# Selective scan: the logarithm's error on ScalarE and TensorE, diagonal taps on ScalarE, two states per half on VectorE alone

**Trace summary.** One profiled execution on the slowest core, in us unless ns is written; L12 is line 12 of the kernel. 1 busy time (PEld: TensorE's weight loads), 2 busy tenths in 40 slices (PEclk: granted clock), 3 DMA queues, 4 the chain that ended last, 5 costly groups with the idle time before them and its releaser, 6 DMA issues. The chain is left out here.

```text
span 4210.3 us, 47286 instructions
## 1 busy us (share of the span) xinstructions
PE 3635.0 (86%) x15355; PEld 1743.4 (41%) x15355; DVE 2959.2 (70%) x4185; ACT 1801.8 (43%) x3009; POOL 1463.2 (35%) x1046
## 2 busy tenths in 40 slices
PE   6889865999999999898999879785876888689898
PEld 2333333555555555542333344333332333244454
DVE  3999988578777884457888266527667999834663
ACT  3655541222222221243777453327664655421244
POOL 1889854122211220063000100004436999800122
PEclk8999987999999999997999989896998999989999
DMA  3455441122233212266774110001005555412420
GB/s 104 128 149 141 128 136 54 49 85 69 80 100 100 80 32 72 114 152 97 78 78 47 53 60 0 3 9 64 0 0 141 139 137 138 131 39 70 79 55 22
DMA packets 249834, 338.37 MB, mean 80 GB/s; under 512 B 45602, under 2 KB 147522, under 8 KB 248036
## 3 DMA queue, kind: packets, MB, share of 16 engines
q1 hardware_dynamic: 249620, 335.70, 32.1%
HBM read 284.38 MB, written 53.35 MB: 80 GB/s over the span
## 5 line engine op out<-in xcount | busy, mean ns | idle before, releaser
L727 ACT ACTIVATE m_dA<-m_delta,m_a_neg 128x512 f32<-128x512 f32 x512 | 349.8, 690 | 411.1 <-DVE m_H_bank L806 344.2
L566 PE MATMUL m_y<-m_H,ident 128*128 128x512 f32 x512 | 283.3, 641 | 150.0 <-DVE m_H L823 149.6
L1913 DVE TENSOR_REDUCE a_core_minus_max<-a_core_a 128x1 f32<-128x512 f32 x512 | 317.1, 684 | 59.9 <-PE a_core_a L1739 59.9
L747 POOL TENSOR_TENSOR m_dB<-m_du,m_BC 128x1024 f32<-128x1024 f32 x128 | 302.0, 2360 | 123.0 <-DVE m_du L786 84.5
L736 POOL TENSOR_TENSOR m_H<-m_H,m_BC 128x512 f32<-128x512 f32 x240 | 306.7, 1278 | 95.8 <-DVE m_H L815 95.4
L747 POOL TENSOR_TENSOR XN<-m_du,m_BC 128x1024 f32<-128x1024 f32 x128 | 305.9, 2390 | 2.6 <-DMA m_BC<-bc_ready 2.6
L1865 ACT ACTIVATE X<-a_core_s 128x512 f32<-128x512 f32 x512 | 264.6, 603 | 95.3 <-PE a_core_s L1739 95.2
L1305 POOL TENSOR_TENSOR ctxT<-ctxT,f_scales 128x1024 f32<-128x1024 f32 x48 | 107.0, 2229 | 532.3 <-DVE ctxT L1130 532.3
L574 PE MATMUL m_y<-m_H,ident 128*128 128x512 f32 x512 | 268.4, 612 | 12.0 <-POOL m_H L736 11.9
L1265 ACT ACTIVATE XN<-f_g,f_power_back 128x512 f32<-128x512 f32 x128 | 88.0, 687 | 404.3 <-PE f_g L1202 404.3
L1371 DVE SCALAR_TENSOR_TENSOR XN<-f_u,f_power_back,XN 128x512 f32<-128x512 f32 x128 | 95.8, 748 | 227.9 <-PE f_u L1202 227.9
(11 more groups left out here) (416 smaller groups left out, 8461.5 us busy)
## 6 DMA issues: line engine op xcount, KB each, us to landing
m_BC<-bc_rows SPq DMA_DIRECT2D x224, 512.0 KB, 4.8
XN<-in_L_ffn_w_dram SPq DMA_DIRECT2D x72, 256.0 KB, 2.7
m_BC<-bc_ready SPq DMA_DIRECT2D x32, 512.0 KB, 4.8
ternary<-ctxT SPq DMA_DIRECT2D x96, 128.0 KB, 1.7
a_core_q<-a_q_parts SPq DMA_DIRECT2D x48, 256.0 KB, 12.8
a_core_k<-a_k_parts SPq DMA_DIRECT2D x48, 256.0 KB, 14.8
f_w_tern<-ternary SPq DMA_DIRECT2D x24, 512.0 KB, 6.0
f_core_q<-f_q_parts SPq DMA_DIRECT2D x24, 512.0 KB, 7.9
```

Of the source, the lines that this page charges most:

```text
L566: pe.matmul(ps_y[:, 0, :], ident[:], HD[n % NH], start=False, stop=True, skip_group_check=True).then_inc(s_ad, 1)
L727: act.activation(dA[:, i % NA, :], delta[b % 2][:, e, :], ACT.Exp, scale=a_neg[:, e, k % N:k % N + 1]).then_inc(s_dA, 1)
L747: pool.tensor_tensor(dB[n % ND][:], du[b % 2][:, h * EH:(h + 1) * EH, :], BC[n % NS][:, 0:1, :].broadcast_to([P, EH, L]), ALU.mult).then_i ...
L1913: dve.tensor_reduce(mx[u % 2][:, qt, h:h + 1], ps_a[:, at % NR, 0:n], AX.X, ALU.max, negate=True).then_inc(s_red, 1)
```

**Old kernel.**

- time, median of 3 runs (lowest to highest): 4210.7 us (4209.96 to 4212.67)
- the profiled execution: its time / its span: 4212.01 us / 4210.3 us
- busy over the span: TensorE, VectorE, ScalarE, GpSimd: 3635.0, 2959.2, 1801.8, 1463.2 us
- busy from 300 to 400 us (in `m0`): TensorE, VectorE, ScalarE, GpSimd: 87.17, 93.48, 53.50, 90.41 us
- busy from 3400 to 3500 us (in `m3`): TensorE, VectorE, ScalarE, GpSimd: 86.42, 93.49, 54.97, 90.42 us
- one decay row on ScalarE (128x512): 690 ns
- one Ln on ScalarE (128x1024); one table load: 1056 ns; 1283 ns
- GpSimd's product in `m3`: idle before it, waiting for VectorE's second scan: 41.7 us, 41.6 us

**Computes.**

```python
x = jnp.einsum('bld,ed->bel', in_proj)           # then a causal convolution with 4 taps
u = silu(conv(x) + conv_b)
x_dbl = jnp.einsum('bdl,ed->bel', u, x_proj_w)   # -> dt_low (16 rows), B (16), C (16)
dt = jax.nn.softplus(dt_proj(dt_low) + dt_proj_b)
def step(state, inp):                            # 512 steps in time
    d, b, c, u = inp
    dA = jnp.exp(d[..., None] * A)
    state = state * dA + (d * u)[..., None] * b[:, None, :]
    y = jnp.einsum('bdn,bn->bd', state, c)
    return (state, y)
y = (y + D * u) * silu(z)
```

**Patch.** State 9 of a half gives way to states 5 and 12 as those where VectorE multiplies both blocks. The error's two operations go from VectorE to ScalarE: t = e + 1, then t = 1 - t, and TensorE's sum has four terms, ln(1 + e) + e + (1 - (1 + e)) + relu(z). The logarithm of a batch is one activation of 128x2048, where it was two of 128x1024. The diagonals of the other layer's weights are made by ScalarE, those before the first loop stay on VectorE. The order of the small items in the 32 steps of a batch moves with it.

```diff
dA, ps_H = chip.ps(name + "_dA", [P, NA, L], F32, st), chip.ps(name + "_H_bank", [P, L], F32, st)
-        OWN = (9,)
+        OWN = (5, 12)
...
         s_dt, s_ab, s_e, s_ln = sem("dt"), sem("dt_abs"), sem("dt_exp"), sem("dt_ln")
-        s_c, s_err, s_sum, s_del, s_du = sem("dve_chain"), sem("log_error"), sem("summed"), sem("delta"), sem("du")
+        s_one, s_back, s_sum, s_del, s_du = sem("one_more"), sem("one_less"), sem("summed"), sem("delta"), sem("du")
...
         PROJECT, TURN, CONV, XDBL, STEP = (0, 1, 2, 3), (5, 6, 11, 12), (7, 8, 9, 10), 13, (16, 17, 18, 19)
-        SILU, EXP, LOG, ERROR, SUM = (10, 13), (21, 22), (22, 23), (22, 24), (23, 24, 26, 27)
-        LAG, TIMES_U, COPY_SUM = 3, 2, 4
+        SILU, EXP, ONE, BACK, LOG = (10, 13), (21, 22), (22, 23), (23, 24), 24
+        SUM, TIMES_U, COPY_SUM = (24, 25, 27, 28), (26, 27, 29, 30), (28, 29, 31, 31)
+        LAG = 3
...
                     pe.wait_ge(s_relu, b * EB + i + 1)
-                    pe.wait_ge(s_ln, 2 * b + i // EH + 1)
-                    pe.wait_ge(s_err, 2 * b + i // EH + 1)
-                    pe.matmul(out, ident[:], delta[b % 2][:, i, :], start=True, stop=False)
+                    pe.wait_ge(s_back, 2 * b + i // EH + 1)
+                    pe.wait_ge(s_ln, b + 1)
+                    pe.matmul(out, ident[:], xin[:, i, TAPS - 1:], start=True, stop=False)
                     pe.matmul(out, ident[:], du[b % 2][:, i, :], start=False, stop=False)
+                    pe.matmul(out, ident[:], delta[b % 2][:, i, :], start=False, stop=False)
...
             if given:
-                for sem_, count in ((s_xin, EB), (s_u, EB), (s_dblc, 1), (s_ab, EB), (s_relu, EB), (s_e, 2), (s_ln, 2), (s_del, EB)):
+                for sem_, count in ((s_xin, EB), (s_u, EB), (s_dblc, 1), (s_ab, EB), (s_relu, EB), (s_e, 2), (s_one, 2), (s_back, 2), (s_ln, 1), (s_del, EB)):
...
                 if b:
-                    act.wait_ge(s_err, 2 * b)
+                    act.wait_ge(s_sum, b * EB)
...
                 act.activation(xin[:, rows, TAPS - 1:], delta[b % 2][:, rows, :], ACT.Exp, scale=-1.0).then_inc(s_e, 1)
-            def log_part(b, h):
+            def one_more(b, h):
...
                 act.wait_ge(s_e, 2 * b + h + 1)
-                act.activation(delta[b % 2][:, rows, :], xin[:, rows, TAPS - 1:], ACT.Ln, bias=1.0).then_inc(s_ln, 1)
+                act.activation(du[b % 2][:, rows, :], xin[:, rows, TAPS - 1:], ACT.Identity, bias=1.0).then_inc(s_one, 1)
+
+            def one_less(b, h):
+                rows = slice(h * EH, (h + 1) * EH)
+                act.wait_ge(s_one, 2 * b + h + 1)
+                act.activation(du[b % 2][:, rows, :], du[b % 2][:, rows, :], ACT.Identity, scale=-1.0, bias=1.0).then_inc(s_back, 1)
+
+            def log_part(b):
+                act.wait_ge(s_e, 2 * (b + 1))
+                act.activation(delta[b % 2][:], xin[:, :, TAPS - 1:], ACT.Ln, bias=1.0).then_inc(s_ln, 1)
...
                 for h in range(2):
-                    log_part(0, h)
+                    one_more(0, h)
+                for h in range(2):
+                    one_less(0, h)
+                log_part(0)
...
                             exp_part(b + 1, EXP.index(k))
-                        if k in LOG:
-                            log_part(b + 1, LOG.index(k))
-                        if k - COPY_SUM in SUM:
-                            copy_sum(b + 1, SUM.index(k - COPY_SUM))
+                        if k in ONE:
+                            one_more(b + 1, ONE.index(k))
+                        if k in BACK:
+                            one_less(b + 1, BACK.index(k))
+                        if k == LOG:
+                            log_part(b + 1)
+                        for e in range(EB):
+                            if k == COPY_SUM[e]:
+                                copy_sum(b + 1, e)
+                    if (b, k) in DIAGONALS:
+                        act.wait_ge(nxt.s_small, nxt.SMALL)
+                        if then:
+                            act.wait_ge(s_conv, B * EB)
+                        e = DIAGONALS[b, k]
+                        for i in range(TAPS):
+                            act.activation(taps[:, e, i, :], ident[:], ACT.Copy, scale=nxt.small[:, e, i:i + 1]).then_inc(s_diag, 1)
...
         def _(dve):
-            ch = Chain(dve, s_c)
...
             if given:
-                for sem_, count in ((s_err, 2), (s_du, EB)):
-                    dve.sem_inc(sem_, count)
+                dve.sem_inc(s_du, EB)
...
             norm.moments(dve)
-
-            def log_error(b, h):
-                rows = slice(h * EH, (h + 1) * EH)
-                ex, t = xin[:, rows, TAPS - 1:], du[b % 2][:, rows, :]
-                dve.wait_ge(s_e, 2 * b + h + 1)
-                ch.step(dve.tensor_scalar(t, ex, 1.0, -1.0, ALU.add, ALU.add))
-                dve.tensor_tensor(t, ex, t, ALU.subtract).then_inc(s_err, 1)
...
             if not given:
-                for h in range(2):
-                    log_error(0, h)
...
                         norm.inverse(dve)
-                    if (b, k) in DIAGONALS:
-                        if then:
-                            dve.wait_ge(nxt.s_small, nxt.SMALL)
-                            dve.wait_ge(s_conv, B * EB)
-                        diagonals(DIAGONALS[b, k], nxt.small)
...
                     if b + 1 < NB:
-                        if k in ERROR:
-                            log_error(b + 1, ERROR.index(k))
-                        if k - TIMES_U in SUM:
-                            times_u(b + 1, SUM.index(k - TIMES_U))
+                        if k in TIMES_U:
+                            times_u(b + 1, TIMES_U.index(k))
```

**Predicted.** VectorE and GpSimd run nearly level; VectorE work removed shortens the step until GpSimd bounds it. 99 - 20 (ScalarE) - 5 (start) = about 74 us, less a few for own products' waits, so 70: 4140 us, range 4108 to 4172.

**Effect.** The edit saved 1.3% of the run time.

The changed kernel takes 4158.23 us (median of 4 runs, 4155.94 to 4161.42) beside 4211.68 us before: ratio 0.9872, 95% interval 0.986 to 0.9883, or 53 us less. The profiled execution's span is 4159.7 us, 50.6 us less than before.

A forecast was written before the change was run, and what follows sets the result against it.

The forecast's parts named there:

- 99 us off VectorE: Both selective-scan stages: VectorE's net relief, about 52 + 47 us, after about 7 us per stage for added products.
- the logarithm's error left VectorE: Both scan stages: removes 27.6 + 19.3 us from VectorE in the first, 24.4 + 13.4 in the second.
- GpSimd as the next bound: Scan stages: shorter VectorE work shortens the step until GpSimd bounds it, capping gains at some 64 and 50 us.
- The charge for ScalarE: Scan batches: new steps, diagonals and joint logarithm delay decay rows; 3 us for each of seven batches, about 20 us.
- The steps ahead of the first loop: Before the first loop: ScalarE's new steps cost 4 to 5 us.
- The diagonals: Late diagonals leave VectorE for ScalarE: 16.4 us removed in the first scan stage, 16.0 in the second.
- The own states: Scan stages: one more VectorE product per half, 5.5 us per stage, about 7 us with semaphore gaps.
- The strongest way to slower: Scan stages: ScalarE's queue starves scans beyond the relief, 15 us for each of seven batches, about 4222 us; slower 0.03.

**Why the prediction was right in its way and the gain 17 us too large.**

The forecast was 4140 us, 70 us gained, with a range of 4108 to 4172; measured were 4158.2 us and 53. It took 99 us off VectorE and gave back 20 for ScalarE, 5 for the start and a few for own products. In the profiled executions the scan steps lost 92.4 us of VectorE's work and got 39.0 us more of its idle time, and the start took 9.7 more, which is a gain of 43.7 of the 50.6 us there. The other 7.0 us came from stretches in which the two programs do the same work, so that much of the nearness is luck.

**The main cause: the logarithm's error left VectorE.** With this part alone, its joint logarithm and its order of items included, the kernel took 4161.9 us beside 4214.0 us of the kernel before, 52 us less, as much as the whole change. The forecast argued this way, that VectorE sets the step and work taken from it shortens it, and its sum of relieved busy time was nearly right: 99 us net forecast, 92.4 measured in the scan steps. The price was already in the profile: 52.0 + 32.7 us for 16 operations of each kind whose shortest cases are 0.68 and 1.22 us, because beside GpSimd's instructions they took up to 7.25 and 3.25 us. In a batch of the second stage the step with the first of them took 10.3 us, and 3.1 with the error gone and state 9 alone.

**GpSimd as the next bound: not reached, and close.** The forecast let GpSimd cap the gain at some 64 and 50 us per stage, and took the products moved from it for part of that. The stages gained 25.0 and 28.4 us, and GpSimd still waited 64.7 us for VectorE's scans in the changed kernel. With state 9 alone on VectorE, and eight products per stage back on GpSimd, the kernel took 4148.3 us, 10 us less, so the relief of GpSimd did not carry the gain. Of the scans' waits there only 9.2 us were for GpSimd, and 62.7 for ScalarE's decay rows: what kept the stages above GpSimd's limit was for the most part ScalarE. But the limit is near. In that kernel GpSimd executes for 435.2 of 464.4 us of the first stage's steps and 436.0 of 447.8 of the second's, so not all of the 62.7 us could be won.

**The charge for ScalarE, "3 us for each of seven batches, about 20 us": right at its place, and half of the whole.** The scans' waits for decay rows grew by 41.1 us, from 32.8 to 73.9. By the steps in the timelines, about 24 us of it lie in steps 20 to 26, where ScalarE's queue is the steps dt, two exponentials, four new operations and the joint logarithm between two table loads of 1.28 us: 2.53 us per batch at the scan behind the logarithm, which was forecast, and 5 us more in the batch where the 16 diagonals (0.40 us each) stand in the same steps. Another 3.8 us are in steps 3 to 6 of the batch where the second stage makes its diagonals. Another 14 us lie in steps 9 to 15, behind the SiLU, and no term stood for them: 31.7 us instead of 17.6. They come with the two own states, those for which VectorE multiplies both blocks. With state 9 alone they are 17.2 us (16.4 with the error's move alone), and with states 5 and 12 they are 30 to 34 us in all four kernels that had them, also with the error left on VectorE. About 6.8 us of them are TensorE's: in four of the seven batches its clock fell in the convolution ahead of the SiLU, and the scan waited 4.3 us instead of 2.6.

**The steps ahead of the first loop, "4 to 5 us": 9.7 measured, and 7.6 to 8.3 in the three other kernels that begin with the same instructions.** The new operations are 4 of it: the logarithm ends at 82.6 us instead of 78.6. The other part was missed: the joint logarithm holds back the first half's sum too, which had begun at 77.88 us, before the second half's logarithm was done, and TensorE's fourth term lengthens each sum. The first sum of the softplus and its product du took 2.0 us longer, at matmuls that took nearly twice as long as those of later sums, and the products du then come 3.43 us apart instead of 2.57, three times 0.86 us. Without ScalarE's two steps the first scan came 5.0 us earlier.

**The diagonals: right in sign.** With them back on VectorE the kernel took 4175.9 us, 18 us more; with state 9 alone they were worth 13.6 us (4161.9 and 4148.3). That is about half of their 32.4 us on VectorE before. Back there, in the changed kernel, they cost VectorE 26.0 us in the scan steps, and its idle time was 10.2 us less.

**The own states: a loss, and one that depends on what else is changed.** The forecast charged about 14 us for a second one per half. Between two kernels that differ in nothing else, both with the error moved and the diagonals on VectorE, it is 14.0 us (4175.9 and 4161.9), and 10 us with the diagonals on ScalarE. The 10 us are made up otherwise than forecast: 11.1 us of products and 14.5 us of waits behind the SiLU, less 9.1 us of waits for TensorE and some smaller ones. In the kernel before, with the error on VectorE, states 5 and 12 with the diagonals moved took 4194.7 us, 19 us less, of which the two batches with diagonals make 18.2: there the own states cost almost nothing.

The strongest way to slower, a starving of 15 us per batch by ScalarE's queue, named the right place at four times the size: the 24 us of steps 20 to 26 are about 3.4 for each of seven batches, and with all 41.1 us about 6.

Open: the stages between the two scans, which the change does not touch, took 5.2 us less in the profiled execution; in those of the five other kernels they took 1.4 to 6.2 us less (1.4 with the error left on VectorE). No run isolates why.

**What to carry to other kernels.**

Where two engines' operations hold each other up, the mean duration in the row is the price of the operation at that place, so compare it with the shortest case of the same row: a short operation far above it is worth moving to an engine that does not wait. An engine at half load is not a free place for it: count the longest stretch in which its queue makes nothing that the bound engine needs, against the buffers' lead. Test the parts of a combined change one by one, and on both sides, for here one part paid all, and another cost 10 to 14 us beside it and almost nothing without it. And set the busy time of the next engine against the stage: a wait for one engine is worth no more than the idle time that the other has left.

**What the runs showed of the hardware.**

VectorE's addition of two constants to a 128x1024 tile took 0.68 us at its shortest and 7.25 at its longest, and its scaling of a 128x128 tile 0.27 and 4.97; ScalarE's operations of the same kinds kept within 0.04 us (384 to 415 ns for a diagonal). The Trainium skill, page "SBUF — State Buffer", section "Who interferes with whom", has TensorE and ScalarE wait for no one there, and ScalarE's rows agree.

TensorE's clock lengthened waits. In the second batch of the second stage the second SiLU waits for its convolution; windows of the changed kernel (us, then busy us and instructions of TensorE, its weight loads, VectorE, ScalarE and GpSimd, then the granted clock, DMA share and GB/s):

```profile
3304.00:3307.00 3.00, 1.30 (x6) 0.47 (x4) 2.87 (x4) 1.23 (x2) 3.00 (x2) 1.00 0.86 216
3307.00:3309.50 2.50, 1.85 (x2) 0.84 (x3) 2.50 (x5) 0.83 (x2) 2.41 (x2) 0.63 0.39 129
3309.50:3314.00 4.50, 4.50 (x10) 2.00 (x9) 4.50 (x6) 2.44 (x4) 4.50 (x3) 0.82 0.49 156
```

and of the kernel with state 9 alone, around the same convolution:

```profile
3297.00:3300.00 3.00, 2.31 (x9) 0.95 (x8) 3.00 (x4) 1.37 (x2) 3.00 (x3) 1.00 0.59 162
3300.00:3303.00 3.00, 3.00 (x7) 1.35 (x8) 3.00 (x4) 0.96 (x3) 3.00 (x2) 1.00 0.48 162
```

After a stretch with TensorE busy 1.30 of 3.00 us, with a wait of 2.35 us for VectorE at its end, the granted clock is 0.63 and 0.82, means of stretches at 1.2 and at 2.4 GHz; the first convolution took 4.38 us instead of 3.60, and the scan of the next step waited 4.30 us for its decay row, where it waited 1.51 us with state 9 alone. With states 5 and 12 and ScalarE's two steps left out, TensorE had the same wait of 2.35 us and kept a granted clock of 1.00, and the scan waited 2.61 us. By this comparison 1.7 us of the 4.30 come from the clock and 1.1 us from the own states; what made the clock fall in one kernel and not in the other stays open. Nor is it one kernel's: with states 5 and 12 the first convolution took 4.3 to 5.5 us, at a mean granted clock of 0.65 to 0.85, in four, five, three and four of seven batches of the four kernels, and 3.60 us at 1.00 in the others; with state 9 alone that was so in one of 21 batches of three kernels.
